# A token-routed transformer layer on one core: the experts' first product with w1 stationary, w1 unsplit, VectorE's block loop unrolled and reordered

**Profile.** The page is one execution under the profiler, slowest core; times in us unless marked ns, Lnnn a source line. Parts: engine busy times, 40 slices in busy tenths (PEclk is TensorE's granted clock), DMA queues, the critical chain, the costliest instruction groups (busy, mean ns, idle before and its releaser), DMA issues.

```text
span 320.8 us, 9598 instructions
## 1 busy us (share of the span) xinstructions
PE 275.4 (86%) x3710; PEld 248.8 (78%) x3711; DVE 172.6 (54%) x491; ACT 130.2 (41%) x354; POOL 64.2 (20%) x102
## 2 busy tenths in 40 slices
PE   7939989999997999998999983657579999999981
PEld 7929969898796899787899772547458999988871
DVE  7974286644877345775445750136136665655540
ACT  3463544647554267445266431120024344244320
POOL 2540002130003220002220000010602344334221
PEclk9976999999998799996799967586769999999997
DMA  7987700302002101000000195291400221221100
GB/s 259 286 332 290 264 2 3 114 3 57 3 2 62 55 25 33 2 4 2 2 0 2 45 393 214 85 410 52 113 12 10 63 74 42 61 62 39 31 3 0
DMA packets 6033, 28.17 MB, mean 88 GB/s; under 512 B 1479, under 2 KB 2771, under 8 KB 4974
## 3 DMA queue, kind: packets, MB, share of 16 engines
q1 hardware_dynamic: 3902, 23.17, 20.0%
q0 software_dynamic: 1792, 4.04, 4.7%
q10 hardware_dynamic: 304, 0.44, 0.4%
HBM read 24.99 MB, written 3.34 MB: 88 GB/s over the span
## 4 chain that ended last, share of the span: by engine, by line
PE 67%; DVE 13%; DMA 6%; issue 6%; ACT 4%; POOL 2%; DVEq 1%; POOLq 0%; SPq 0%; ACTq 0%
PE psum L429 25%; PE psum L711 10%; PE psum L499 8%; DMA token_table<-rows 5%; PE psum L474 4%; PE psum L488 4%; PE psum L699 3%; PE psum L460 2%; PE psum L414 2%; PE psum L537 2%; DVE top L997 2%; PE psum L561 1%; DVE kT L998 1%; PE psum L422 1%; ACT w1B_part L783 1%
## 5 line engine op out<-in xcount | busy, mean ns | idle before, releaser
L1291 POOL TENSOR_SCALAR veps<-mv 96x1 f32<-96x1 f32 x24 | 8.2, 342 | 170.7 <-DVE mv L951 170.3
L429 PE MATMUL psum<-xn_hi,wq_parts 128*128 128x288 f32 x144 | 37.3, 328 | 4.0 <-DVE late_r L971 2.9
L711 PE MATMUL psum<-w2s,kT 128*128 x192 | 34.8, 331 | 2.4 <-DVE kT L1223 1.4
L711 PEld LDWEIGHTS psum<-w2s,kT 128*128 128x128 f32 x192 | 30.8, 190 | 4.7 <-issue 4.4
L499 PE MATMUL psum<-wo,oT 128*96 128x192 f32 x144 | 32.6, 390 | 0.7 <-ACT oT L819 0.7
L429 PEld LDWEIGHTS psum<-xn_hi,wq_parts 128*128 128x128 f32 x144 | 26.4, 203 | 5.0 <-issue 3.2
L499 PEld LDWEIGHTS psum<-wo,oT 128*96 128x96 f32 x144 | 27.8, 200 | 2.4 <-issue 0.8
L429 PE MATMUL psum<-late_r,wq_parts 128*128 128x288 f32 x96 | 29.1, 310 | 0.0
L429 PE MATMUL psum<-wq_parts,xn_hi 128*100 128x384 f32 x96 | 28.5, 350 | 0.0
L1342 POOL DMA_INDIRECT out<-oT,ids x16 | 16.1, 1007 | 54.9 <-DVE oT L1230 54.9
L911 ACT ACTIVATE qT<-qT 128x512 f32<-128x512 f32 (+1 forms) x32 | 15.1, 515 | 25.0 <-DVE qT L1216 24.9
(11 more groups left out here) (151 smaller groups left out, 586.4 us busy)
## 6 DMA issues: line engine op xcount, KB each, us to landing
w2s<-w SPq DMA_DIRECT2D x1, 4608.0 KB, 16.1
xb<-xT SPq DMA_DIRECT2D x4, 864.0 KB, 4.8
w1A_in<-w SPq DMA_DIRECT2D x3, 1024.0 KB, 7.4
w1B_in<-w SPq DMA_DIRECT2D x3, 1024.0 KB, 9.8
late<-b SPq DMA_DIRECT2D x1, 3072.0 KB, 11.8
token_table<-rows SPq DMA_DIRECT2D x3, 432.0 KB, 3.2
late<-w_proj SPq DMA_DIRECT2D x1, 960.0 KB, 4.9
kT<-b SPq DMA_DIRECT2D x1, 768.0 KB, 4.3
```

The lines of the kernel that those rows point to most:

```text
L429: mm = pe.matmul(dst, lhsT, rhs, start=(i == 0), stop=(i == len(parts) - 1))
L711: mm = pe.matmul(psum[:, 6, 0:D], hidT[i % 2][:, c * P:(c + 1) * P], w2s[:, bass.ds(e, 1), c, :], start=(c == 0), stop=(c == FCH - 1))
```

**Old kernel.**

- median of three runs: 322.96 us
- the profiled execution, device time: 322.51 us
- its span, first to last instruction: 320.8 us
- TensorE busy: 275.4 us, 86%
- VectorE, ScalarE, GpSimd busy: 172.6, 130.2, 64.2 us
- mean granted clock of TensorE: 0.899 of full speed
- up(0) starts, last VectorE result: 229.91, 314.35 us

**Computes.**

```
h = tokens(x)                      # 36 patches of 16 x 16 per image: 1152 tokens of 192, sum over 5 channel mixes
h = h + attention(layernorm(h))    # 12 heads of 64, within one image; logits * 8; softmax; W_out
h = h + ffn(layernorm(h))
# ffn: e = argmax(softmax(x @ gate_w + gate_b)), and for that expert of 8:
#      gelu(x @ w1[e] + b1[e]) @ w2[e] + b2[e],   w1[e] 192 x 768, w2[e] 768 x 192; exact gelu
```

**Modification.**

- **Experts.** w1 and b1 come in one array `w1_b1` (per expert 768 columns of w1's first 128 rows, 384 columns that hold its last 64 rows twice over, one hidden chunk on partitions 0 to 63 and the next on 64 to 127, and 6 of b1), loaded unsplit behind `load_x(1)` with b2; w2 gets memory of its own and is loaded behind the first row store. In the expert loop ScalarE copies the tile's w1 and b1 to one of four fixed places (`take_w1`). `up` has w1 stationary and x moving, in fp32: per pair of hidden chunks two matmuls of 128 rows and two of 64 rows on the array's two halves. Its result is the hidden already transposed, so gelu takes b1 as its bias, reads PSUM and writes `hidT`; hidden transposes, `add_b1` and the copies go. x is copied by VectorE alone. TensorE's order for tile i is up(i+1), turn_x(i+2), down(i); the transposed x and the down's result have two banks each.
- **Blocks.** `split_w1` and `round_w1` go. VectorE's block loop is unrolled; the softmax's order is soften 0, normalise 0, soften 1, soften 2, normalise 1, normalise 2, soften 3, with normalise 3 after the next body's take_tokens(0) (first of all in the last body); `rank_tokens` of block b-1 stands between take_xn_lo 1 and 2 of block b, in the last body after normalise 3.
- **Last body of TensorE.** turn_rows(0) moves behind project_to(1), and six clock-keeping transposes come behind gate(b, 0, 2). Before the expert loop there are 30 instead of 16.
- **Choosing.** `choose_experts` reads the logits in PSUM, the expert one-hots are written in place in `onehots`, and GpSimd makes the last block's `at_slot`.

```diff
+UP = FF + FF // 2 + FCH
...
+IDS_BANK, FX_BANKS, Y_BANKS = 4, (7, 4), (5, 6)
...
+        w1s = sb("w1s", [P, EXPERTS, UP])
+        w2s = sb("w2s", [P, EXPERTS, FCH, D])
+        b2s = sb("b2s", [P, EXPERTS, D])
+        wp_last = w2s[:, :, :, :].rearrange("p e c d -> p (e c d)")[:, 0:2 * REPR * D].rearrange(
+            "p (r h e) -> p r h e", r=REPR, h=2)
...
+        w1_tile = [late[:, i * UP:(i + 1) * UP] for i in range(4)]
+        fxA, fxB = [[qTf[:, (2 * i + k) * SLOT:(2 * i + k + 1) * SLOT] for i in range(2)] for k in range(2)]
...
-            load_w1(0)
...
             load_x(1)
-            sp.wait_ge(w1_here, 32)
-            load_w1(1)
-            sp.wait_ge(w1_here, 64)
-            sp.wait_ge(weff_ready[CHANNELS - 1], 1)
-            load_w1(2)
+            sp.dma_start(w1s[:, :, :], w1_b1).then_inc(w1_here, 16)
+            sp.dma_start(b2s[:, :, :], b2.partition_broadcast(P)).then_inc(b2_here, 16)
             def send_rows(b):
...
             for b in range(NB - 1):
                 if b + 2 < NB:
                     load_x(b + 2)
-                if b == NB - 2:
-                    complete(sp, product(VALUES[-1], b))
+                send_rows(b)
+                if b == 0:
+                    sp.wait_ge(weff_ready[CHANNELS - 1], 1)
                     sp.dma_start(w2s[:, :, :, :], w2).then_inc(w2_here, 16)
-                send_rows(b)
-            sp.wait_ge(av_full, NU * NB)
-            sp.dma_start(b2s, b2.partition_broadcast(P)).then_inc(b2_here, 16)
-            sp.dma_start(b1s, b1.partition_broadcast(P)).then_inc(b1_here, 16)
...
                     attend_next(1)
                     project_to(0)
                     attend_next(2)
-                    turn_rows(0)
                     attend(3, b)
                     project_to(1)
+                    turn_rows(0)
                     project_to(2)
                     turn_rows(1)
                     gate(b, 0, 2)
+                    keep_clock(6, TR_BANK)
                     turn_rows(2)
                     gate(b, 2)
                     ranks(b)
...
             def turn_x(r, i):
                 j = r * 4 + i
+                dst = psum[:, FX_BANKS[i % 2], :]
                 pe.wait_ge(xg_here[i % 4], r * 16 + 16 * (i // 4 + 1))
                 pe.wait_ge(fx_ready, j)
-                pe.transpose(psum[0:DA, 7, 0:SLOT], xg[i % 4][:, D:D + DA], ident[:, :])
-                pe.transpose(psum[0:DB, 7, SLOT:2 * SLOT], xg[i % 4][:, D + DA:2 * D],
-                             ident[:, :]).then_inc(fxt_full, 1)
+                pe.transpose(dst[0:DA, 0:SLOT], xg[i % 4][:, D:D + DA], ident[:, :])
+                pe.transpose(dst[0:DB, SLOT:2 * SLOT], xg[i % 4][:, D + DA:2 * D], ident[:, :]).then_inc(fxt_full, 1)
             def up(r, i):
+                j, p2 = r * 4 + i, i % 2
+                wA, wB = w1_tile[i % 4][:, 0:FF], w1_tile[i % 4][:, FF:FF + FF // 2]
+                pe.wait_ge(w1_ready, j + 1)
+                pe.wait_ge(fx_ready, j + 2)
+                for c in range(0, FCH, 2):
+                    at = c // 2 * P
+                    for k in range(2):
+                        pe.matmul(psum[:, 2 * p2 + k, at:at + SLOT], wA[:, (c + k) * P:(c + k + 1) * P], fxA[p2],
+                                  start=True, stop=False)
+                    for k in range(2):
+                        rows_ = slice(DB * k, DB * (k + 1))
+                        mm = pe.matmul(psum[:, 2 * p2 + k, at:at + SLOT], wB[rows_, at:at + P], fxB[p2][rows_, :],
+                                       start=False, stop=True)
+                mm.then_inc(up_full, 1)
+            def down(r, i):
                 j = r * 4 + i
                 e = pe.value_load(tile_expert[0:1, bass.ds(j, 1)], min_val=0, max_val=EXPERTS - 1)
-                pe.wait_ge(fx_ready, j + 1)
-                p2 = i % 2
...
+                pe.wait_ge(y_ready, j)
                 for c in range(FCH):
...
+                    if c % 2 == 0:
+                        pe.wait_ge(hid_ready, FCH // 2 * j + c // 2 + 2)
+                    mm = pe.matmul(psum[:, Y_BANKS[i % 2], 0:D], hidT[i % 2][:, c * P:(c + 1) * P],
                                    w2s[:, bass.ds(e, 1), c, :], start=(c == 0), stop=(c == FCH - 1))
                 mm.then_inc(down_full, 1)
             keep_clock(24, TR_BANK)
             pe.wait_ge(in_tile_ready, 1)
             for i in range(NB * NT):
+                if i == (NB - 1) * NT:
+                    pe.wait_ge(at_slot_ready, 1)
                 mm = pe.matmul(psum[:, IDS_BANK, 0:FFT], at_slot[:, i, :], in_tile[:, i, :],
                                start=(i == 0), stop=(i == NB * NT - 1))
             mm.then_inc(ids_full, 1)
             pe.wait_ge(tiles_ready, 1)
-            pe.wait_ge(w1_split, NB)
             pe.wait_ge(w2_here, 16)
-            keep_clock(16, TR_BANK)
+            keep_clock(30, TR_BANK)
             turn_x(0, 0)
+            turn_x(0, 1)
             up(0, 0)
-            turn_x(0, 1)
-            up(0, 1)
-            turn_x(0, 2)
             def four_tiles(r, last):
                 for i in range(4):
-                    turn_hidden(r, i)
+                    if not last or i < 3:
+                        up(r, i + 1)
                     if not last or i < 2:
-                        up(r, i + 2)
-                    if not last or i < 1:
-                        turn_x(r, i + 3)
+                        turn_x(r, i + 2)
                     down(r, i)
...
+            act.wait_ge(tiles_ready, 1)
+            act.wait_ge(w1_here, 16)
+            def take_w1(r, i):
+                e = act.value_load(tile_expert[0:1, bass.ds(r * 4 + i, 1)], min_val=0, max_val=EXPERTS - 1)
+                act.copy(w1_tile[i % 4], w1s[:, bass.ds(e, 1), :].rearrange("p o f -> p (o f)")).then_inc(w1_ready, 1)
...
+                j, p2 = r * 4 + i, i % 2
+                act.wait_ge(up_full, j + 1)
+                for c in range(FCH):
+                    ge = act.activation(hidT[p2][:, c * P:(c + 1) * P],
+                                        psum[:, 2 * p2 + c % 2, c // 2 * P:(c // 2 + 1) * P], ACT.Gelu,
+                                        bias=w1_tile[i][:, UP - FCH + c:UP - FCH + c + 1])
+                    if c % 2:
+                        ge.then_inc(hid_ready, 1)
+            for i in range(3):
+                take_w1(0, i)
...
+                    gelu(r, i)
                     if not last or i < 1:
-                        round_x(r, i + 3)
+                        act.wait_ge(hid_ready, FCH // 2 * (r * 4 + i) + 1)
+                        take_w1(r, i + 3)
...
+            def soften_all(b):
+                soften(0, b)
+                normalise(0, b)
+                soften(1, b)
+                soften(2, b)
+                normalise(1, b)
+                normalise(2, b)
+                soften(3, b)
+            soften_all(0)
...
                 def choose_experts():
                     dve.wait_ge(small_full, 2 * b + 1)
-                    dve.tensor_copy(lg[:, :, :].rearrange("p t e -> p (t e)"),
-                                    psum[0:TT, SMALL_BANK, 0:NT * EXPERTS]).then_inc(small_free, 1)
-                    dve.wait_ge(small_free, 2 * b + 2)
-                    passed("dve", dve)
+                    lg = psum[0:TT, SMALL_BANK, 0:NT * EXPERTS].rearrange("p (t e) -> p t e", t=NT)
                     for t in range(NT):
                         ins = dve.max(lgmax[:, t, :], lg[:, t, :])
                     own(ins)
                     passed("dve", dve)
                     for t in range(NT):
                         ins = dve.max_index(lgidx[:, t, :], lgmax[:, t, :], lg[:, t, :])
-                    own(ins)
+                    ins.then_inc(small_free, 1)
+                    dve.wait_ge(small_free, 2 * b + 2)
                     own(dve.tensor_copy(chosen[:, :], lgidx[:, :, 0]))
-                    dve.tensor_tensor(onehot[:, :, :], iota[:, 0:EXPERTS].unsqueeze(1).to_broadcast([TT, NT, EXPERTS]),
+                    dve.tensor_tensor(onehots[:, b * NT:(b + 1) * NT, :], iota[:, 0:EXPERTS].unsqueeze(1).to_broadcast([TT, NT, EXPERTS]),
                                       chosen[:, :].unsqueeze(2).to_broadcast([TT, NT, EXPERTS]),
...
+                    ins = dve.scalar_tensor_tensor(slot_f[:, :], nth[:, tiles], -float(SLOT), rank[:, :], ALU.mult, ALU.add)
+                    if b == NB - 1:
+                        ins.then_inc(slot_ready, 1)
+                        return
+                    own(ins)
                     for t in range(NT):
-                        ins = dve.tensor_scalar(at_slot[:, bass.ds(b * NT + t, 1), :].rearrange("p o s -> p (o s)"),
-                                                iota[:, :], slot_f[:, t:t + 1], left[:, t:t + 1], ALU.is_equal, ALU.mult)
+                        ins = dve.tensor_scalar(at_slot[:, b * NT + t, :], iota[:, :], slot_f[:, t:t + 1],
```

(27 more changed lines are left out.)

194 lines of the change are left out of this document (27 added, 167 removed).

**After the run.** Faster: a run takes 7.5% less time than it did.

The kernel after the change takes 298.47 us (median of 4 runs, 296.59 to 300.28) against 322.87 for the kernel before (321.94 to 323.25): a ratio of 0.925, 95% interval 0.917 to 0.933. The forecast was 293 with a range of 283 to 304; the direction held, and the time came out 5.5 above the forecast. The profiled execution took 296.83 us, span 295.1, so the span is 25.7 shorter (320.8 - 295.1) where 30.5 was predicted.

The account below looks back on a forecast made before the run. TensorE was taken as the bound, losing time to idle gaps and the half clock after them. Gains 10.0 + 2.7 + 9.8 + 0.7 + 7.3 = 30.5 shorten the span from 320.8 to 290.3; time 293 us, range 283 to 304.

Parts of the forecast that it names:

- 10.0 + 2.7 predicted: Blocks 0 to 2: 10.0 us from removing idle gaps and half clock at block starts, 2.7 from dropping the w1 split.
- the two waits: Blocks: TensorE waits of 0.4 (q copy behind a cast) and 0.7 (softmax behind a w1 subtraction); 0.9 gained per block.
- 9.8 predicted: Last block: no wait for the row store behind w2, attend(3) ahead of turn_rows(0); last turn_rows at 204.1 for 213.92.
- 0.7 + 0.2 predicted: Choosing experts and ids: 0.7 us gained up to the ids' matmul, then 0.2 to up(0), which starts at 229.7 for 229.91.
- 7.1 predicted: Expert stage from up(0) to VectorE's last result: 77.3 us instead of 84.44, with up at 2.40 and a 2.5 clock fall.
- The bound of 0.29: Experts: going from full array to halves and back costs at most 0.29 us each time; 0.23 was taken for three.
- Rival 1: Experts: a drain at each of six mode changes per tile, up 2.82, experts 6.7 longer, 299 to 300 us; chance 0.17.
- rival 3: Experts: 64-row pairs fully side by side (up 1.95) and no clock fall before the experts, 283 us; chance 0.15.
- Rivals 4 and 5: Last block's rows still wait, 302 us, chance 0.06; clock stays at half in the expert loop, 360 us, chance 0.02.
- rival 2: Block starts: the clock falls although the gap is gone, from small attention tiles; 6.7 less gain, 299 to 300; chance 0.15.
- Blocks 42 us apart or a little less: Sign for the blocks: distance between successive blocks, before 46.54 and 47.61 us; above 44 would make the prediction wrong.
- an up of 2.4: Sign for the experts: each tile's up takes 2.4 us and a tile 4.6 to 4.7.

Follow-up runs that it names:

- ranks_first: Changed kernel with normalise(3) and rank_tokens(b-1) put back ahead of take_tokens(0): two runs at 301.25 and 301.55 us, two at 310.11 and 310.71; ratio 0.952 to the kernel before.
- the two experiments: Kernel before with the row store issued ahead of w2: ratio 0.983; changed kernel with w2 ahead of the row store again: 304.71 us, ratio 0.962.
- slots_on_vector: Changed kernel with the last block's slot one-hots moved from GpSimd back to VectorE, one execution: 296.45 us, for 296.83.
- keep_16: Changed kernel with 16 instead of 30 clock-keeping transposes before the expert loop, one execution: 303.33 us, 6.5 longer than the kernel after.
- up_one_trip: Changed kernel with all of an up's 128-row matmuls first, then all its 64-row ones: 286.86 us, ratio 0.907 to the kernel before.

**Why the prediction was right, and where its steps failed.**

**Blocks, 10.0 + 2.7 predicted, 14.6 found.** Right in its direction, and in part in its mechanism. VectorE's lateness made the gap, and putting ranks and normalise(3) back ahead of take_tokens brings it back (`ranks_first`). But that order is only 0.67 of the 1.65; the other 1.0 is the longer way through rank_tokens in the old loop, which I had priced at the last block's 2.49 and which takes 3.45 there (93.07 to 96.52), idle time at the loop's turn included. The fall goes with the gap, but not each time: behind both gaps of 1.65 before, behind one of two of 0.67 in `ranks_first`, and at the starts of blocks 1 and 2 in none of the ten traces in which TensorE doesn't wait there. The whole excess of 10.0 was counted as falls that always come; the trace of before is one of 322.51 us, and how much of the 14.6 an execution near 317 would lose isn't known.

The 2 us more can be placed. From q/k to token products it is 23.38 (64.65 to 88.03) for 24.34, the 0.9 of the two waits, as forecast. But from there to the next q/k products blocks 1 and 2 take 16.88 (88.03 to 104.91) where I had kept block 0's 17.72. Block 0 was no floor: it takes 17.44 in the kernel after and in `ranks_first` alike, so the order of normalise(3) doesn't set it, and in all three traces TensorE stands idle in an attend at 58 us, waiting for nothing that the profile shows (0.63 before, 0.35 in the other two). Why blocks 1 and 2 don't have that, the traces don't tell. The moved ranks cost nothing, as forecast.

**Last block, 9.8 predicted, 10.0 found.** The transfer order is 6.9 to 8.0 of it, by the two experiments; the rest, put down to TensorE's order, is argued and not shown. Inside, two errors cancel. ScalarE's copy, from which I counted attend(3) and project(1), ended 12.05 us behind the start on the last scores (195.96 - 183.91) and now ends 10.8 behind it (179.40 - 168.61): I had kept a time that itself stood in the old order. And I had not read that take_rows(0) stands ahead of take_attended(3) on ScalarE, so that from take_o(1) to the last row transposes it is 5.98 (182.61 to 188.59) for 5.13, with the 0.96 of wait in it. That the sum came within 0.2 is luck. The fall ahead of the first projection stayed (3.69 for some 2.1), as it was in the kernel before.

**Choosing and ids, 0.7 + 0.2 predicted, 0.4 + 0.4 found.** The cover named was the right one: 24 transposes, not the one-hots, decide (`slots_on_vector`). They took 5.17 in place of 4.47: the granted clock stayed at 0.50 from 192 to 196 us behind a stretch in which TensorE was busy for 0.52 of 2 us (190 to 192), while before it was up again at 222. So less of the time saved on VectorE arrived.

**Experts, 7.1 predicted, -0.4 found: the step that failed.** The sum 16 x (2.40 + 2.02) + 14 x 0.22 + 1.0 + 2.5 was off in these places:
- up measured 2.98 for 2.40, and the x transposes behind it 0.37 for 0.22: 0.58 x 16 + 0.15 x 14 = 11.4. Within the up the pairs were better than taken (0.66 for 0.87) and the round trips much dearer: five changes inside the up at 0.20 to 0.21 and 0.15 at its end make 1.2, for 0.23 in all. That is the mis-sized term, and most of the miss. The sum took 0.23 for three round trips while its own bound allowed 0.29 for each, and no row stood behind the choice. The bound of 0.29 on a round trip rested on one row of 48 records of 36 columns and on what they would take one after the other; no row of the kernel before alternates full-array and half-array matmuls a few at a time. The measured round trip is 0.39.
- the clock did not fall before up(0), 2.5 too much; with 16 in place of 30 transposes it falls and costs 6.5 (`keep_16`). I had credited the 30 with 1.5 us less idle time and still chosen the fall.
- a down was 1.95 for 2.02 (1.1), and the 1.0 for register loads and waits within downs was not there.
- the two ends, which the sum left out, take the rest, some 0.7: up(1) stands directly behind up(0) with one change more (0.64 for 0.44), and the last two downs take 4.11 for 3.90.

11.4 + 0.7 - 2.5 - 2.1 = 7.5, the miss of this stage.

Rival 1, which stood beside the forecast, was right in its mechanism and too low in its price: it had up at 2.82 and 299 to 300 for the whole. The 2.98 is beyond it; the 298.47 lies near its 299 to 300 because terms of the blocks and of the clock made up for the rest. The Trainium skill, "TensorEngine Tiling (Array Packing)", Key Properties, says that changing the tiling mode drains the engine. The traces agree that each change costs time, though a drain as such they don't show: four 128-row records take 0.44 behind a down and 0.64 behind a group of halves, and 0.45 throughout where there are no halves. Both conditions of rival 3 came (pairs side by side, no fall before the experts), and its time did not, since it gave the changes no price. Rivals 4 and 5 did not come, nor did rival 2 at the block starts. The clock does still fall among the attention tiles of the last block and, in some executions, of block 0, but TensorE also waits there (0.71 before the projection at 173 us), and no run separates the two. Nor does it always fall: in `up_one_trip`, behind the same tiles and the same wait of 0.71, that projection takes 2.16 and not 3.69.

**The signs.** "Blocks 42 us apart or a little less" came as 40.3; "an up of 2.4" as 2.98, and up "outside 1.95 to 2.82" was named as what would make it wrong. By this sign the step of the experts was wrong. That the time landed inside the range says little for the sum: the range was wide enough for it (300.4 without the 2 us more in the blocks would also lie in it), and the same change gave 24.4 us against one set of runs of the kernel before and 17.7 against another, where the prediction trusted a run to 0.65.

**What to carry to other kernels.**

Count how often TensorE goes between full-array and part-array matmuls, and put all of one kind together before the other: here a way there and back cost 0.4 us, and three of them in a tile (1.2) were dearer than the 0.68 that the halves saved. A price bounded from a long run of alike instructions says nothing about alternating them; where no row of the profile alternates, widen that term or have a rival for it at twice the bound. And read, for each transfer that a late wait names, what was issued ahead of it on its queue: one moved line was 7 us of its stage.

**What the runs showed of the hardware.**

- Each change between 128-row and 64-row fp32 matmuls costs about 0.2 us on TensorE, in either direction (0.64 for 0.44 going back, 0.42 for the 0.22 of two pairs going there), 0.15 where a lone transpose follows (0.26 for 0.11).
- Two 64-row fp32 matmuls on opposite halves run fully side by side: twelve records of 128 columns in 0.66 us, as six of 128 rows.
- The same program gets its clock falls in different places from one execution to the next: two stretches more at 0.50 in the trace of 299.48 us than in that of 296.83, in `ranks_first` a fall behind one of two equal gaps of 0.67, and in `up_one_trip` none behind the last block's wait of 0.71, behind which the clock fell in the kernel after.
- TensorE was busy for 0.50 of the 2 us from 202 on in `keep_16`, just ahead of up(0), and some 13 us at half clock followed (one trace); in the kernel after, with 14 transposes more in front, it was busy for 0.95 of the same 2 us, and the clock stayed.
- Three instructions of 96x128 that take VectorE 0.85 us take GpSimd 2.63.
